# Second layer of a CIN: partial sums of two neighbouring tiles side by side, added together on GpSimd

## What was changed

The partial sums acc_a, acc_d, prod and x2 get a further dimension of two, for the two tiles of a pair; the buffers alternate by pair instead of by tile. GpSimd does seven adds for a pair, each over both tiles' halves, and signals x2 for both at once; for the last pair it does each tile by itself. The matmuls of both tiles' pair sums stand in every odd tile, ahead of its chunks 1 and 5, and their saves ahead of ScalarE's chunks 2 and 6. ScalarE's and VectorE's waits count pairs. Two buffers of weights used only at the start (w0_a, w0_b) lie in out1 and out2.

```diff
-PAIR_AT, SAVE_AT = 4, 6
+PAIR_AT, SAVE_AT = (1, 5), (2, 6)
...
-        acc_d = [sb(f"acc_d{p}", [P, 2, HID]) for p in range(2)]
-        acc_a = [sb(f"acc_a{p}", [P, CJ, HID]) for p in range(2)]
-        prod = [sb(f"prod{p}", [P, CJ, HID]) for p in range(NA - 1)]
-        x2 = [sb(f"x2_{p}", [P, HID]) for p in range(2)]
+        acc_d = [sb(f"acc_d{p}", [P, 2, 2, HID]) for p in range(2)]
+        acc_a = [sb(f"acc_a{p}", [P, 2, CJ, HID]) for p in range(2)]
+        prod = [sb(f"prod{p}", [P, 2, CJ, HID]) for p in range(NA - 1)]
+        x2 = [sb(f"x2_{p}", [P, 2, HID]) for p in range(2)]
...
-                pe.matmul(pair_ps[:, :, :], x2[tile % 2][:, :], diag[par][:, t, :, :],
+                pe.matmul(pair_ps[:, :, :], x2[tile // 2 % 2][:, tile % 2, :], diag[par][:, t, :, :],
...
-                    if c == PAIR_AT and tile >= 2:
-                        pair_sums(tile - 2)
+                    if c in PAIR_AT and tile % 2 and tile > 1:
+                        pair_sums(tile - 3 + PAIR_AT.index(c))
...
                 if k == 0:
-                    if tile >= 2:
-                        act.wait_ge(s_x2, tile - 1)
-                    dst = acc_a[tile % 2]
+                    if tile >= 4:
+                        act.wait_ge(s_x2, tile // 2 * 2 - 2)
+                    dst = acc_a[tile // 2 % 2]
                 else:
-                    if tile >= 1:
-                        act.wait_ge(s_chain, CHAIN * (tile - 1) + k)
+                    if tile >= 2:
+                        act.wait_ge(s_chain, CHAIN * (tile // 2 - 1) + k)
...
-                    if c == SAVE_AT and tile >= 2:
-                        if tile == 2:
+                    if c in SAVE_AT and tile % 2 and tile > 1:
+                        if tile == 3:
...
-                        save_pair(tile - 2)
+                        save_pair(tile - 3 + SAVE_AT.index(c))
...
-                    acc = acc_d[tile % 2][:, f % 2, :]
-                    if f == 0 and tile >= 2:
-                        dve.wait_ge(s_x2, tile - 1)
+                    acc = acc_d[tile // 2 % 2][:, tile % 2, f % 2, :]
+                    if f == 0 and tile >= 4:
+                        dve.wait_ge(s_x2, tile // 2 * 2 - 2)
...
-            for tile in range(NTILES):
-                par = tile % 2
-                whole, half = acc_a[par][:, :, :], acc_a[par][:, 0:2, :]
-                chained = CHAIN * tile
+            def sum_tiles(p, both, tiles, chained):
+                last = 2 * p + both.stop - 1
+                a, d = acc_a[p % 2][:, both, :, :], acc_d[p % 2][:, both, :, :]
                 for k in range(NA - 1):
-                    pool.wait_ge(s_act, act_through(tile, ACT_CHUNKS[k + 1]))
-                    add(whole, whole, prod[k][:, :, :], chained + k).then_inc(s_chain, 1)
-                add(half, half, acc_a[par][:, 2:4, :], chained + NA - 1).then_inc(s_chain, 1)
-                pool.wait_ge(s_dve, dve_through(tile, DVE_CHUNKS[-1]))
-                add(half, half, acc_d[par][:, :, :], chained + NA).then_inc(s_chain, 1)
-                if tile >= 2:
-                    pool.wait_ge(s_pair, tile - 1)
-                add(x2[par][:, :], acc_a[par][:, 0, :], acc_a[par][:, 1, :],
-                    chained + CHAIN).then_inc(s_x2, 1)
+                    pool.wait_ge(s_act, act_through(last, ACT_CHUNKS[k + 1]))
+                    add(a, a, prod[k][:, both, :, :], chained + k).then_inc(s_chain, 1)
+                add(a[:, :, 0:2, :], a[:, :, 0:2, :], a[:, :, 2:4, :], chained + NA - 1).then_inc(s_chain, 1)
+                pool.wait_ge(s_dve, dve_through(last, DVE_CHUNKS[-1]))
+                add(a[:, :, 0:2, :], a[:, :, 0:2, :], d, chained + NA).then_inc(s_chain, 1)
+                if p >= 2:
+                    pool.wait_ge(s_pair, 2 * p - 2)
+                add(x2[p % 2][:, both, :], a[:, :, 0, :], a[:, :, 1, :], chained + CHAIN).then_inc(s_x2, tiles)
+            for p in range(NTILES // 2 - 1):
+                sum_tiles(p, slice(0, 2), 2, CHAIN * p)
+            for n in range(2):
+                sum_tiles(NTILES // 2 - 1, slice(n, n + 1), 1, CHAIN * (NTILES // 2 - 1 + n))
```

More of the change, by code:

```diff
@@ L112, in cin_kernel @@
         r_ps = psum("r_ps", [P, GROUP_B])
-        w0_a = sb("w0_a", [P, ZT, HID])
-        w0_b = sb("w0_b", [P, ZT, HID])
         w0_h = sb("w0_h", [P, ZT, HID], F32R)
@@ L143, in cin_kernel @@
         out2 = sb("out2", [P, BATCH])
+        w0_a = out1[:, 0:ZT * HID].rearrange("p (g m) -> p g m", m=HID)
+        w0_b = out2[:, 0:ZT * HID].rearrange("p (g m) -> p g m", m=HID)
         s_w0_in = sem("s_w0_in")
@@ L351, in weigh @@
                 if k == 0:
+                    if tile >= 4:
+                        act.wait_ge(s_x2, tile // 2 * 2 - 2)
+                    dst = acc_a[tile // 2 % 2]
+                else:
                     if tile >= 2:
-                        act.wait_ge(s_x2, tile - 1)
-                    dst = acc_a[tile % 2]
-                else:
-                    if tile >= 1:
-                        act.wait_ge(s_chain, CHAIN * (tile - 1) + k)
+                        act.wait_ge(s_chain, CHAIN * (tile // 2 - 1) + k)
                     dst = prod[k - 1]
@@ L360, in weigh @@
                 for s in range(CJ):
-                    last = act.activation(dst[:, s, :], y[bank][:, s, :], ACT.Copy,
+                    last = act.activation(dst[:, tile % 2, s, :], y[bank][:, s, :], ACT.Copy,
                                           scale=xn[g % 2][:, t, CJ * c + s:CJ * c + s + 1])
```

## The computation

```python
B, F0, D = 1024, 39, 16          # as used; all three layers have 128 outputs

def _cin_layer(X0, Xi, W, b):
    H = W.shape[0]
    F0_, Fi = (X0.shape[1], Xi.shape[1])
    Wr = W.reshape(H, F0_, Fi)
    return jnp.einsum('hjk,bjd,bkd->bhd', Wr, X0, Xi) + b[None, :, None]

Xi = X0 = embedded_features       # (1024, 39, 16) float32
res = []
for W, b in ((W0, b0), (W1, b1), (W2, b2)):
    Xi = _cin_layer(X0, Xi, W, b)
    res.append(Xi.sum(axis=2))    # sum over d
return jnp.concatenate(res, axis=1)
```

## Baseline

| what | value |
|---|---|
| time, median of 3 | 1196.19 us |
| the profiled execution's own time | 1196.66 us |
| its span | 1194.9 us |
| TensorE matmul busy | 1165.6 us (98%) |
| VectorE busy | 1029.4 us (86%) |
| ScalarE busy | 905.6 us (76%) |
| GpSimd busy | 983.3 us (82%), 912 instructions |
| TensorE's wait for x2 ahead of a pair sum | 6.6 us, once |
| mean granted TensorE clock | 0.993 |

### Profiler output for the unedited kernel

How to read it: one execution, slowest core, us unless ns; L and a number is a source line. 1 busy time by engine, 2 the same in 40 slices (tenths; PEclk the granted TensorE clock), 3 DMA queues, 4 the chain that set the end, 5 groups by cost and what they waited for, 6 DMA issues and landing times.

```text
span 1194.9 us, 20407 instructions
## 1 busy us (share of the span) xinstructions
PE 1165.6 (98%) x5328; PEld 952.2 (80%) x5328; DVE 1029.4 (86%) x2965; ACT 905.6 (76%) x2958; POOL 983.3 (82%) x912
## 2 busy tenths in 40 slices
PE   4999999999999999999999999999999999999996
PEld 2888888788887888788887888888888788887885
DVE  5999996999879998899979999799996999969972
ACT  4888885788768886788857888588885788857882
POOL 4989996899868997789978899689896899968983
PEclk9999999999999999999999999999999999999998
DMA  8322221122221122221122221122220222202001
GB/s 299 154 86 86 86 84 38 51 86 85 86 83 27 63 86 85 83 85 33 57 86 84 84 85 44 46 85 85 84 85 3 86 86 86 84 12 76 7 1 53
DMA packets 32837, 89.73 MB, mean 75 GB/s; under 512 B 22096, under 2 KB 26448, under 8 KB 28496
## 3 DMA queue, kind: packets, MB, share of 16 engines
q1 hardware_dynamic: 32000, 87.45, 20.3%
q10 hardware_dynamic: 720, 0.98, 0.3%
HBM read 86.84 MB, written 1.57 MB: 74 GB/s over the span
## 4 chain that ended last, share of the span: by engine, by line
PE 93%; DVE 4%; issue 1%; DMA 1%; POOL 1%; ACT 0%; POOLq 0%; ACTq 0%; DVEq 0%
PE y L253 23%; PE y L255 23%; PE y L254 23%; PE r_ps L301 6%; PE pair_ps L290 6%; PE x_ps L253 4%; PE x_ps L255 4%; PE x_ps L254 4%; DVE acc_d L467 2%; DVE z L423 1%; PE x_ps L266 1%; DMA w_b<-w0b 1%; POOL acc_a L541 1%; DVE z_l L436 1%; DVE out L447 0%
## 5 line engine op out<-in xcount | busy, mean ns | idle before, releaser
L541 POOL TENSOR_TENSOR acc_a<-acc_a,prod 128x512 f32<-128x512 f32 x512 | 694.7, 1357 | 131.1 <-ACT prod L361 82.6
L361 ACT ACTIVATE prod<-y,xn 128x128 f32<-128x128 f32 x2048 | 584.7, 374 | 171.8 <-PE y L255 142.7
L467 DVE SCALAR_TENSOR_TENSOR acc_d<-y,xn,acc_d 128x128 f32<-128x128 f32 x2176 | 616.4, 341 | 69.9 <-PE y L255 66.5
L253 PE MATMUL y<-w_h,x_h 128*128 128x512 f32 (+1 forms) x1280 | 534.3, 417 | 2.7 <-DVE x_l L442 1.7
L255 PE MATMUL y<-w_h,x_l 128*128 128x512 f32 (+1 forms) x1280 | 498.2, 389 | 0.0
L254 PE MATMUL y<-w_l,x_h 128*128 128x512 f32 (+1 forms) x1280 | 497.5, 389 | 0.0
L253 PEld LDWEIGHTS y<-w_h,x_h 128*128 128x128 f32 x1280 | 241.3, 189 | 67.7 <-DVE acc_d L467 11.2
L254 PEld LDWEIGHTS y<-w_l,x_h 128*128 128x128 f32 x1280 | 241.9, 189 | 54.8
L255 PEld LDWEIGHTS y<-w_h,x_l 128*128 128x128 f32 x1280 | 240.9, 188 | 50.5
L361 ACT ACTIVATE acc_a<-y,xn 128x128 f32<-128x128 f32 x512 | 146.6, 370 | 34.3 <-PE y L255 28.9
L423 DVE TENSOR_TENSOR z<-xa 128x512 f32<-128x512 f32 x189 | 171.2, 906 | 0.2
(11 more groups left out here) (34 smaller groups left out, 518.8 us busy)
## 6 DMA issues: line engine op xcount, KB each, us to landing
xa<-x_all SPq DMA_DIRECT2D x31, 2304.0 KB, 8.6
diag<-x_row SPq DMA_DIRECT2D x256, 10.0 KB, 2.0
xn<-x_row SPq DMA_DIRECT2D x32, 80.0 KB, 8.0
w_s<-w SPq DMA_DIRECT2D x1, 2496.0 KB, 14.4
pair<-w SPq DMA_DIRECT2D x9, 256.0 KB, 15.4
out<-out SPq DMA_DIRECT2D x3, 512.0 KB, 2.6
xa<-x_all SPq DMA_DIRECT2D x1, 1024.0 KB, 10.5
xa<-x_all SPq DMA_DIRECT2D x1, 768.0 KB, 7.7
```

The lines of the kernel that those rows point to most:

```text
L253: pe.matmul(out_, w_h, m_h, start=start, stop=False)
L361: last = act.activation(dst[:, s, :], y[bank][:, s, :], ACT.Copy, scale=xn[g % 2][:, t, CJ * c + s:CJ * c + s + 1])
L467: step = dve.scalar_tensor_tensor(out=acc, in0=y[bank][:, s, :], scalar=x, in1=acc if f else b1_row[:, :], op0=ALU.mult, op1=ALU.add)
L541: return pool.tensor_tensor(out_, in0, in1, ALU.add)
```

## On the chip

The kernel now needs 9.3% more time.

The kernel after takes 1306.99 us (median of 4 runs, 1306.26 to 1307.74) against 1196.22 us before: ratio 1.0925, 95% interval 1.0909 to 1.094. It is 110.8 us slower.

What follows compares the result with a forecast made beforehand. The prediction took TensorE to bound the kernel and to wait on GpSimd after the change: 1196 us, plus 60 us for the loop's stalls and 4 us at the end, gives 1260 us, range 1222 to 1288.

Steps and rivals of the forecast that it cites:

- the loop through GpSimd: ScalarE's chunk 2 of the odd tile, pair's adds, TensorE's chunk 1 of the next odd tile: 17.0 to 18.2 us.
- TensorE bounds the kernel and has no slack: From 30 to 600 us of the kernel before, TensorE is busy for 569.50 of 570.00 us.
- A pair's adds take 13.5 to 14.7 us, gaps included: GpSimd's merged adds for two tiles, against 15.2 us a pair before; 1024 elements take 2.5 to 2.65 us.
- That gain is off the path: GpSimd's work shrinks, but GpSimd isn't the bottleneck, so its shorter adds in themselves don't shorten the kernel.
- one stall of 1.8 us in each step and one of 0.2 us: TensorE waiting on the loop, say 17.7 us: 2.0 x 31, less a little at layer 2, is 60 us.
- TensorE's own work in the two halves of a step: 15.9 us from tile 3 to tile 1 of the next step, 17.5 us from tile 1 to tile 3.
- The end grows by 4 us: Last two tiles' single adds queue behind a whole pair, where TensorE already waits 6.6 us for GpSimd: 4 us more.
- The sum had no other term: The forecast added only the loop's and the end's cost, 64 us, to 1196 us, giving 1260 us.
- The way to the other side, a larger cost per instruction and thus a pair of 12 us: Loop closes inside TensorE's 15.9 us, only a shorter end left: about 1193 us; faster by over 0.2% had chance 0.04.

## Afterwards

### Why the prediction was wrong

The main cause of the measured outcome: VectorE's z products (two operands in SBUF) and GpSimd's adds hold each other up, and the change made one add 2.4 us long instead of 1.3. A z that comes during an add lasts until after its end, up to 2.2 us beyond its own 0.68; VectorE then empties a bank of y late, and TensorE, the bound, stops. With the pair sums moved three chunks later, so that nothing waits for x2, the kernel still took 1295.9 us; with z formed from one SBUF operand on top of that, 1199.1 us. The 96.9 us between them are what these waits cost, of the 110.8 us lost; TensorE's wait for x2, the loop through GpSimd, cost 37.0 us by itself, and the two together were the whole loss but 3 us.

Point by point:

- **TensorE bounds the kernel and has no slack.** Right: from 30 to 600 us it was busy for 569.5 of 570 us before and for 534.4 after.
- **A pair's adds take 13.5 to 14.7 us, gaps included.** Right for adds left alone: with z formed from one SBUF operand it was 13.7 us (609.83 to 623.57) from the first add to the end of the last. In the kernel after, the durations alone sum to 13.8 us in the mean (4 x 2.52 + 1.47 + 1.39 + 0.81), and in the stretch looked at, where z held three of the adds up, it was 15.1 us to the pair sum (607.74 to 622.85).
- **That gain is off the path.** Right: GpSimd was busy for 87.3 us less, and the kernel with both causes taken away (1199.1 us) is no faster than before.
- **A loop from ScalarE's chunk 2 through the adds to TensorE's chunk 1, of 17.0 to 18.2 us, with one stall of 1.8 us in each step and one of 0.2 us.** The mechanism was right and its size high. With z formed from one SBUF operand and all else as in the change, the loop was 17.2 us (pair sums ahead of chunk 1 at 606.41 and 623.62 us). TensorE's own work in the two halves of a step, forecast at 15.9 and 17.5 us, was 16.1 and 17.7 us where nothing held it up (pair sums at 661.68, 677.74 and 695.43 us in the kernel with tile-by-tile adds and z of one SBUF operand). So there was one wait in a step, of 1.0 us, the second fell away, and the kernel took 37 us more than with the loop open, where 60 us had been forecast.
- **The end grows by 4 us.** About right: the waits of TensorE's matmuls for x2 after 1240 us sum to 9.8 us, against 6.6 us before.
- **The sum had no other term.** This is the step that failed. The sum was 1196 us, 60 us for the loop and 4 us for the end: it let a longer GpSimd instruction matter only through x2 and put what it does to VectorE at nothing, without a word on VectorE. VectorE was in fact busy for 112.7 us longer, and TensorE waited for it. The missing term was worth 97 us alone, and 71 us on top of the loop's 37 (1307.0 against 1236.1 us with z formed from one SBUF operand). So 1260 us was forecast with a top of 1288, and 1307 us came. That the forecast is only 47 us off, and not 70, is luck: the loop was put at 60 us and was worth 37.
- **The way to the other side, a larger cost per instruction and thus a pair of 12 us**, did not come: 1024, 512 and 256 elements took 2.41, 1.29 and 0.73 us undisturbed, 1.9 and 1.8 times as long for twice the elements.

The trace of the kernel before held the warning: z took between 0.68 and 1.78 us for the same shape, a mean of 0.91, while z_l of the same size, with one operand in PSUM, stayed within 669 and 693 ns. Such a spread with no wait before it, whose excess (1.1 us) stays below the length of one GpSimd add (1.3 us), was here a wait inside the instruction: with z formed from one SBUF operand it was gone.

The length of an add is the larger factor: with the pair sums moved later, issuing each long add as two halves brought 1295.9 down to 1221.4 us although GpSimd had more to do. Where the adds fall in time is the second: tile-by-tile adds took 1232.0 us with both pair sums in every second tile and 1199.5 us with them at their old places, z at 1204 and 921 ns. Why these places bring z and the adds together was not followed further; that the cost goes through z is shown by 1190.2 us with z of one SBUF operand in the slower of the two.

### What to carry to other kernels

Before GpSimd instructions are merged into longer ones, look for VectorE instructions with two SBUF operands: each may wait for the rest of a running GpSimd instruction, so the price can grow with the length of one instruction even while the sum of GpSimd's work falls, and it is paid on VectorE. In the profile compare min and max of one shape: a wide spread without an idle time in front can be such waits, and here an operand in PSUM instead of SBUF took them away. Read what the bounding engine waits for from its weight loads as well as from its matmuls. And where a result feeds the engine that bounds the kernel, count the time from its last input to its use, not only the engine's load.

### What the runs showed of the hardware

- z with both operands in SBUF took 0.68 to 2.89 us beside GpSimd's adds; with one in SBUF and one in PSUM (an add in place of the product, of the same size) it took 0.677 to 0.690 us in all 186 cases, beside the same adds. Both wrote to PSUM.
- It works both ways: an add of 1024 elements took 2.41 us alone and 3.02 us when a z had started beside it, and a z that started 0.16 us after an add ended 0.54 us after the add's end.
- GpSimd's float32 add of two tensors in SBUF, 128 partitions: 2.41 us for 1024 elements, 1.29 for 512, 0.73 for 256. By these durations merging two instructions of 512 saved some 0.2 us.
- The kernel before paid a little for it as well: its weight loads waited for acc_d for 11.2 us. With tile-by-tile adds and z of one SBUF operand none did, VectorE was busy for 978.8 us instead of 1029.4, and the time was 1190.2 us, 6 us below before; that kernel also has the change's buffers and both pair sums in one tile.
- TensorE's loss shows in its weight loads: their waits for acc_d were 11.2 us before, 48.6 with tile-by-tile adds and the change's places (35 us slower) and 108.4 after the change (110.8 us slower, with the loop's waits beside them), while the matmuls' own waits for it were 0, 9.1 and 68.0 us.
